# Second attention: three VectorE operations moved to ScalarE and x's normalisation moved to GpSimd

### Which function is being tuned?

```python
x = _layernorm(h)
local_out  = softmax(mask(q @ k.T / sqrt(16))) @ v           # 8 heads of 16, within 128 tokens
latent_out = softmax(mask(rq @ gk.T / sqrt(16))) @ gv * valid # 4 heads of 16, over 64 chunks
gate  = sigmoid(concat([x, local_flat]) @ Wg + bg)            # one number a token
remote = latent_flat @ Wro + bro
fused = gate * local_flat + (1.0 - gate) * remote
h = h + fused @ Wo + bo
```

### Which lines change?

VectorE no longer writes `cat1`, and no longer normalises `x` in this attention. ScalarE writes the three parts of `cat1` with Copy activations, at the start of its step, ahead of the eviction of the projections. GpSimd normalises `x` in two operations (minus the mean, times the reciprocal deviation) behind the one that computes that factor, ahead of the products over the heads. New waits keep `mv` and `loc1`/`lat1` from being overwritten before their new readers are done.

```diff
+                def normalised(b, v):            # GpSimd
+                    n = 2 * NB + b + 1
+                    pool.wait_ge(g["ln_xT_psum"], n - 2)
+                    pool.tensor_tensor(xhat[:, v, :], h[:, b, :], mv[:, v, 0:1].to_broadcast([P, P]), ALU.subtract).then_inc(g["less_mean"], 1)
+                    pool.wait_ge(g["ln_rstd"], n)
+                    pool.wait_ge(g["less_mean"], b + 1)
+                    pool.tensor_tensor(xhat[:, v, :], xhat[:, v, :], rstd[:, v].to_broadcast([P, P]), ALU.mult).then_inc(g["ln_xhat"], 1)
+
                 def att1(t, j, u):
                     if live(t, 0):
                         ln_rstd(2, t, u)
+                        normalised(t, u)
...
                 def att1(t, j, u):               # ScalarE
+                    if live(t, 5):
+                        b, v = t - 5, 1 - u
+                        act.wait_ge(g["gate1"], b + 1)
+                        if later(b, 2):
+                            act.wait_ge(g["catT1_psum"], b - 1)
+                        act.activation(cat1[:, v, 0:P], loc1[:, v, :], ACT.Copy, scale=gd1[:, v, 2:3])
+                        act.activation(cat1[:, v, P:P + LH * LD], lat1[:, v, :], ACT.Copy, scale=gd1[:, v, 3:4])
+                        act.activation(cat1[:, v, P + LH * LD:], gd1[:, v, 3:4], ACT.Copy).then_inc(g["cat1"], 1)
                     if live(t, 1):
...
                 def att1(t, j, u):               # VectorE
                     if live(t, 0):
+                        if later(t, 2):
+                            dve.wait_ge(g["less_mean"], t - 1)
                         ln_stats(2, t, u)
...
-                        if later(b, 2):
-                            dve.wait_ge(g["catT1_psum"], b - 1)
-                        dve.tensor_scalar(cat1[:, v, 0:P], loc1[:, v, :], gd1[:, v, 2:3], None, ALU.mult)
-                        dve.wait_ge(g["gate1"], b + 1)
-                        dve.tensor_scalar(cat1[:, v, P:P + LH * LD], lat1[:, v, :], gd1[:, v, 3:4], None, ALU.mult)
-                        dve.tensor_copy(cat1[:, v, P + LH * LD:], gd1[:, v, 3:4]).then_inc(g["cat1"], 1)
-                    if live(t, 0):
-                        ln_xhat(2, t, u)
...
+                        if later(b, 2):
+                            dve.wait_ge(g["cat1"], b - 1)
                         dve.tensor_tensor(loc1[:, v, :].rearrange("p (h e) -> p h e", h=H1), heads[:, 0:H1, 0:D1],
```

More of the change, by code:

```diff
@@ L263, in build @@
             "pT0_psum", "pT0", "rsum", "p0_normed", "oT0_psum", "oT0", "y0_psum", "y0_added", "h0", "stored",
-            "waited_pe", "waited_dve")
+            "waited_pe", "waited_dve", "less_mean")
         g = sems
```

### Where does the old version spend its time?

The page is one execution under the profiler, slowest core; times in us unless marked ns, Lnnn a source line. Parts: engine busy times, 40 slices in busy tenths (PEclk is TensorE's granted clock), DMA queues, the critical chain, the costliest instruction groups (busy, mean ns, idle before and its releaser), DMA issues.

```text
span 824.0 us, 14828 instructions
## 1 busy us (share of the span) xinstructions
PE 695.3 (84%) x4762; PEld 586.2 (71%) x4762; DVE 463.1 (56%) x1165; ACT 382.1 (46%) x1159; POOL 204.4 (25%) x321
## 2 busy tenths in 40 slices
PE   2779789999979677518999988688889999999997
PEld 1449678888867576416777777445569999999997
DVE  5746556666635699965899997367732111121112
ACT  2257444545426476513554444156653344344432
POOL 1221001010113466645344331167710000000000
PEclk9999999999968799859999999569979999999999
DMA  6000232323140000000000000000000000000000
GB/s 209 20 1 0 84 112 97 125 83 118 60 193 1 1 0 1 0 0 1 1 1 0 1 0 0 1 2 0 0 1 2 1 14 1 1 13 0 14 1 14
DMA packets 21459, 24.18 MB, mean 29 GB/s; under 512 B 3757, under 2 KB 18216, under 8 KB 21160
## 3 DMA queue, kind: packets, MB, share of 16 engines
q1 hardware_dynamic: 21416, 23.62, 8.3%
HBM read 8.94 MB, written 1.05 MB: 12 GB/s over the span
## 4 chain that ended last, share of the span: by engine, by line
PE 48%; DVE 25%; issue 12%; ACT 7%; POOL 6%; DVEq 1%; DMA 1%; SPq 0%; POOLq 0%; ACTq 0%
PE psum L1528 14%; ACT arena L559 4%; PE psum L1181 4%; PE psum L1517 4%; PE psum L1518 4%; PE psum L1519 4%; DVE arena L941 3%; PE psum L1209 3%; DVE arena L998 2%; DVE big L936 2%; PE psum L1359 2%; DVE big L1015 2%; PE psum L1374 1%; PE psum L1214 1%; PE psum L1225 1%
## 5 line engine op out<-in xcount | busy, mean ns | idle before, releaser
L712 ACT ACTIVATE big<-psum,b1f 128x512 f32<-128x512 f32 x128 | 86.6, 688 | 106.9 <-PE psum L1519 106.8
L1528 PEld LDWEIGHTS psum<-big 128*128 128x128 f32 x1024 | 118.9, 192 | 2.5
L1528 PE MATMUL psum<-big 128*128 128x128 f32 x1024 | 119.5, 275 | 0.0
L1114 DVE SCALAR_TENSOR_TENSOR arena<-psum,arena 128x128 f32<-128x128 f32 x112 | 31.6, 345 | 138.9 <-PE psum L1528 138.9
L380 POOL TENSOR_TENSOR var_eps<-mv,eps 128x1 f32<-128x1 f32 x32 | 6.1, 190 | 193.1 <-DVE mv L778 193.1
L1517 PE MATMUL psum<-xT_all_r,big_r 128*128 (+1 forms) x128 | 53.4, 417 | 0.3 <-DVE arena L1070 0.3
L597 ACT ACTIVATE big<-big 128x128 f32<-128x128 f32 x128 | 37.7, 295 | 28.1 <-DVE big L936 28.1
L1518 PE MATMUL psum<-xT_all_r,big_r 128*128 (+1 forms) x128 | 50.7, 396 | 0.0
L1519 PE MATMUL psum<-wm_r,big_r 128*128 (+1 forms) x128 | 50.6, 396 | 0.0
L559 ACT ACTIVATE arena<-psum,arena 128x128 f32<-128x128 f32 x128 | 44.9, 379 | 9.2 <-DVE arena L859 8.7
L1374 PEld LDWEIGHTS psum<-big 128*128 128x128 f32 x256 | 34.7, 200 | 15.3 <-issue 14.6
(11 more groups left out here) (270 smaller groups left out, 1671.0 us busy)
## 6 DMA issues: line engine op xcount, KB each, us to landing
arena<-big SPq DMA_DIRECT2D x16, 512.0 KB, 3.2
arena<-big SPq DMA_DIRECT2D x16, 256.0 KB, 2.7
big<-w1f_dram SPq DMA_DIRECT2D x1, 2048.0 KB
big<-w2f_dram SPq DMA_DIRECT2D x1, 2048.0 KB
arena<-xT_all SPq DMA_DIRECT2D x16, 64.0 KB, 1.8
out_dram<-arena SPq DMA_DIRECT2D x4, 256.0 KB, 2.3
wkv<-L_attn_Wkv_dram SPq DMA_DIRECT2D x1, 512.0 KB, 4.8
wm<-w1m_dram SPq DMA_DIRECT2D x1, 512.0 KB
```

The costliest lines, as they stand in the source:

```text
L712: act.activation(hidf[:, e % 2, f, :], bank[f], ACT.Gelu_apprx_tanh, bias=b1f[:, e, f:f + 1]).then_inc(g["hf"], 1)
L1528: last = pe.matmul(bank[4 + e % 2][:, u * P:(u + 1) * P], hidf[:, e % 2, f, u * P:(u + 1) * P], w2f[:, e, f, :], start=(f == 0), stop=(f = ...
```

### What were the times without the change?

| | |
|---|---|
| time, median of 3 (lowest to highest) | 827.77 us (827.55 to 828.69) |
| span of the profiled execution | 824.0 us |
| busy over the span: PE, DVE, ACT, POOL | 84%, 56%, 46%, 25% |
| busy in 445 to 481 us (36 us, two pairs of steps): PE, DVE, ACT, POOL | 32.84, 32.76, 17.42, 14.09 us |
| granted TensorE clock in 390 to 510 us | 1.00 |
| granted TensorE clock in 510 to 530 us | 0.62 |
| DVE, `loc1` scaled into `cat1` (L987), 408 to 500 us | 1572 ns mean of 10 |
| DVE, `lat1` scaled into `cat1` (L989) | 581 ns mean of 10 |
| DVE, `gd1` copied into `cat1` (L990), at 463.04 us | 0.14 us |
| DVE, `xhat` (L785) | 333 ns mean of 8 |
| POOL, keys over 8 heads (L446), chunks over 4 heads (L448) | 1896 ns, 612 ns mean of 10 |
| POOL, pair sums (L457), two for a block | 291 ns mean of 20 |

### What was predicted before the run?

VectorE was taken to bound the second attention's full steps, then a new chain at 8.65 us a step; 0.65 us over 11 steps, 7.2 us, less some 0.6 us at the end, gave 821.2 us, range 816.5 to 826.5 us.

### Did it help?

New time over old: 0.9934, so faster.

The kernel takes 821.81 us (median of 4, 821.68 to 822.49) where the one before takes 827.66 us (median of 4, 826.18 to 828.69) on the same chip. The medians lie 5.85 us apart. The ratio is 0.9934, with a 95% interval of 0.9917 to 0.9950, which makes it 5.5 us less, with 4.1 to 6.9 us inside the interval.

The account below looks back on a forecast made before the run.

Parts of the forecast that it names:

- VectorE bounds the full steps: Second attention's full steps: VectorE sets the pace, about 8.2 us of work in a 9.35 us step, TensorE as much.
- only the 0.88 us before the reduction can come back: Of 2.6 us a step off VectorE, only 471.75 to 472.63 us returns, since then TensorE's scores and transposes bind.
- The scaling is held up by GpSimd: One VectorE scaling costs 1.74 us, starting inside GpSimd's 1.90 us product over the keys and ending at nearly the same moment.
- The new chain: Gate to TensorE's next projection about 5.0 us, then 5.4 and 6.85 us: 17.3 us for two steps, 8.65 us each.
- Three copies on ScalarE take 0.7 us: After the gate, ScalarE needs roughly 0.7 us for three copies before evicting the keys' projection (1.1 us).
- 0.65 us over 11 full steps, 7.2 us: Expected gain in the second attention: 0.65 us a step over 11 full steps, 7.2 us.
- The last steps lose 0.6 us: In the last steps ScalarE's copies are longer than VectorE's unhindered ones, costing some 0.6 us.
- GpSimd's normalising ends before TensorE wants it: GpSimd's normalising of x in this attention finishes before TensorE needs it; no size given.
- The other side: Late eviction and extra GpSimd work make two-step rounds 19.1 us: steps 0.2 us longer, kernel 830.5 us; slower by over 0.2%: 0.08.
- The total of 821.2 us: Predicted time of the whole changed kernel, range 816.5 to 826.5 us; chance of faster by over 0.2%: 0.85.

### Why was the prediction right, and where its terms were off?

The main cause of the measured outcome: in the kernel before, VectorE's scaling of the attention rows took 1.57 us in the mean (0.28 us when let alone), because it stood behind a product of GpSimd. So VectorE came 0.65 to 1.07 us late to the scores in each of ten steps. With all work left on VectorE and GpSimd's product merely made to wait for the scaling, the kernel took 821.65 us against 827.23 us, and ten steps took 84.40 us instead of 92.47 us. The change, at 821.81 us with 86.53 us for the ten steps, gets 5.94 of these 8.07 us by taking the scaling away. The Trainium skill, "SBUF — State Buffer", section "Who interferes with whom", states that the port pair shared by VectorE and GpSimd is locked for a whole instruction, that a `tensor_scalar` can need it, and that the one issued second is blocked. The traces agree: 1.74 us instead of 0.28 us, with the end 0.09 us after GpSimd's.

- *VectorE bounds the full steps, with about 8.2 us of work in a step of 9.35 us.* It did set the pace, but by standing, not by its work. The 8.2 us hold the time in which a scaling stood. Over ten steps VectorE was busy for 85.52 us before, and for 67.28 us with the same instructions once GpSimd's product waited: 6.7 us a step, where TensorE was busy for 82.84 us, 8.3 us a step. The figure of 8.2 us also took 36 us for four steps, which lasted 37.41 us, and 9.35 us was read from one pair; ten steps averaged 9.25 us.
- *Of the 2.6 us taken off VectorE only the 0.88 us before the reduction can come back.* Right as a bound: with the collision gone and nothing else added, ten steps gained 0.81 us each, although VectorE kept its work.
- *The scaling is held up by GpSimd.* Right, and shown by the run in which the product waits. The prediction used it to read the stall, but not to see that work need not move at all.
- *The new chain (gate, three copies on ScalarE, eviction, GpSimd's products and pair sums, projection, scores, next gate but one) sets 8.65 us a step.* Right that the chain binds: in the pair read, it measured 5.05 us to the projection, 5.39 us to the end of the scores and 7.11 us to the gate, 17.55 us a round or 8.78 us a step, for the 5.0, 5.4 and 6.85 us that were summed. The mean of ten steps was the forecast 8.65 us, but by luck: single steps took 8.32 to 9.03 us, and the first ones were shorter than that round. With ScalarE evicting first and scaling the gated rows afterwards, so that the eviction no longer waits for the gate, ten steps fell from 86.53 to 84.43 us.
- *Three copies on ScalarE take 0.7 us.* They took 0.76 us from the end of the gate to the start of the eviction. The first takes 0.40 us. The Trainium skill, "ScalarE: Activation LUTs", section "What ACT_TABLE_LOAD costs", gives 186 ns and 0.833 ns an element, and about 93 ns more for an operand with one value a partition; for 128 elements an estimate from that page is 386 ns. The trace has 401 to 405 ns, 4 to 5% more.
- *0.65 us over 11 full steps, 7.2 us.* Mis-sized: it was 0.59 us over ten, 5.94 us. The eleventh interval, ahead of these ten, was 8.32 us in both kernels. The forecast's own 9.35 less 8.65 us is 0.70 us, and no reason stands there for the 0.65 us; the step before was really 9.25 us, which leaves 0.60 us.
- *The last steps lose 0.6 us.* Wrong in its sign here: they gained 1.11 us, under a granted clock of 0.73 instead of 0.66. What the copies on ScalarE cost there is only an estimate from two other executions at nearly the same clock: with the copies on ScalarE behind the eviction this end took 22.33 us at 0.67, with the gated rows scaled on VectorE again and `x` still normalised on GpSimd 21.98 us at 0.68. That is about 0.35 us, over half of what was forecast, and the clock may hold a part of it.
- *GpSimd's normalising ends before TensorE wants it.* Right: in one step it ended at 458.61 us and TensorE transposed `x` at 460.49 us, and with `x` normalised on VectorE again the ten steps took 86.52 us instead of 86.53 us.
- *The other side, a round of 19.1 us.* It did not come; the round is 17.55 us.

The total of 821.2 us stands so close to 821.81 us partly by luck, as errors offset each other: a smaller gain in the steps, a shorter end, 2.29 us more behind this attention and 0.70 us more ahead of it in the profiled execution. Behind it the work is the same. In the stretch from 614 to 634 us the granted clock was 0.91, where the kernel before had 1.00. What sets whether it dips there was not tested.

### What carries over to other kernels?

An instruction whose least time is far below its median (277 ns and 1.6 us here), and which ends just when another engine's does, may be held rather than slow; VectorE's busy time counted that as work. Making the other engine wait shows which it is. Try the order first: one more wait on GpSimd gave at least as much in the steps as moving 2.6 us of VectorE's work to two other engines, and a move that works may do so only because it shifts the other engine's start. When work moves to an engine with idle time, try it behind whatever that engine feeds to others: the same three copies ahead of the evictions cost 2.1 us over ten steps.

### What did the runs show of the hardware?

- VectorE's scalings of 128 and 64 elements a partition were held by GpSimd's product, but the `tensor_scalar` on one element a partition ahead of them (L984 of the kernel before, at 469.93 us, with the product running since 469.76 us) took its usual 0.15 us in all 16 instances (153 to 155 ns).
- It works the other way as well, where VectorE starts first. With `x` normalised on GpSimd and the gated rows scaled on VectorE, GpSimd's multiplication of 128 x 128 started at 466.33 us, 0.05 us after VectorE's 0.25 us scaling, and took 0.46 us instead of 0.40 us.
- The reduction from PSUM took 1.22 to 1.23 us with GpSimd's product under it (459.50 us in the changed kernel) and without.
- In profiled executions the granted clock from 614 to 634 us was 0.91 for the changed kernel and 0.92 with ScalarE evicting first, and 1.00 in the kernel before and in the three other variants. All that follows the attention took 296.31 and 296.20 us in the first two, 294.02 us in the kernel before and 294.68 to 295.05 us in the three others. No edit touched this work.
